# Attention with expert-choice routing in float32 on one core: fewer waits on TensorE, partial logits behind the next batch's scores, x2 and picked kept in 8 KB rows

## The chip, the core and the metric

The kernel runs on one core of a Trainium2 chip. The metric is the device time in microseconds of one execution, the median over repeated runs. A change of some 0.5% (11 us here) is about what such a measurement can tell from no change.

## The reference

32 batches of 256 tokens of width 512 go through a cross attention (16 heads of 32, keys and values from a context of the same shape, weights and bias per projection, layer norm ahead of the queries) and then through a feed-forward stage in which each of 32 experts picks its tokens.

```python
x = x + tanh(g_xattn) * attention(layernorm(x), ctx, ctx)            # 16 heads, softmax over 256 keys
logits = layernorm(x) @ gate_w.T + gate_b                            # (32, 256, 32 experts)
probs = softmax(logits, axis=tokens)
vals, idx = top 8 tokens of each expert and batch
merged = sum over the 8 tokens of vals * token                       # one row for each batch and expert
h = gelu([merged, 1] @ w1[e]);  o = [h, 1] @ w2[e]                   # w1: 513 x 2048, w2: 2049 x 512, 32 experts
out = zeros; out[idx] += vals * o
x = x + tanh(g_ffn) * out
```

## The kernel before

There is no scheduler: every engine's program is written out by hand, and the order of the work is the order of the code, held together by semaphores. `after(engine, semaphore, count)` is a wait; an instruction takes its waits with it, more of them become instructions of their own.

**Attention and routing** (`attention_and_routing`) is a software pipeline over batches. Every engine runs `step(b, g, k)` for b = -2 to 33, where b = 4 g + k; b = 8 to 27 is a hardware loop whose body holds four batches, the rest is written out (`run_batches`). A step has four slots, s = 0 to 3, one for each group of four heads (n = 4 b + s). In step b TensorE works on several batches at once:

- `scores(n)` into the PSUM tile S (24 products in 32-row array tiles), VectorE's `take_max` of it (rawmax, then mx in two parts, L566 to L573), the transposes of mx back into S (L796), ScalarE's copy mxT, and `turned_scores(n)`, the scores again, turned and less their maximum. ScalarE exponentiates them into pT (L508, `expd`), GpSimd adds pairs of its key tiles (L375, `paired`).
- `weigh(n-1)`: the values weighed by pT (L722, 16 records) and the softmax's sums from pairs (L726, 8 records) into O. ScalarE and VectorE normalise (L488, L491, L578 to L584, `o_norm`), ScalarE copies the high half of oT and GpSimd subtracts to get the low half (L369, `o_lo`).
- `project_v` and `project_qk` for batch b + 1 or b (L681, L673), `project_o(b-1, t)` for the two token tiles (L689; both in slot 1, t = 0 ahead of mx's transposes and t = 1 at the slot's end), each product as three float32r products of high and low halves.
- transposes of ct (slot 1) and of the normed xt (slot 2) of batch b + 2 (L658), of x2 of batch b - 1 (slot 3, L664), all through the one PSUM bank M. From x2T come the partial logits (L833), which ScalarE copies to lg_parts (`part_out`) and `fold` sums (L790).
- every fourth step (k = 1) the routing of four batches: softmax over tokens, the top 8 on VectorE, then L840, L848 and L856 on TensorE with ScalarE copies between them.

VectorE adds the residual (`add_residual`, L560, `x2_sum`) and makes the norms. SyncE stores x2 to the output tensor (L345) and later loads x of batch b + 1 into the same row buffer xr; GpSimd adds `res_bias` to it (L380). picked, 128 x 256 for four batches, goes to `picked_scratch` (L384), merged to `merged_scratch` (L392).

**The drain**: steps b = 32 and 33 have no scores left. They hold weigh of the last slot, both project_o of batch 31, its norm, logits and routing.

**Experts and combine** (`experts_and_combine`): 32 experts, 8 MB of weights each, come in 1 MB pieces with rows of 8 KB into a ring of 16 slots (L107). A slot is loaded again when the expert that used it is through. Of the ring, 14 slots are filled during the last steps. At the end x2 is loaded over the ring in 16 pieces (`load_x`, L123), pk from picked_scratch (L913), and outs (L917); TensorE spreads the experts' rows over the tokens (L1045), VectorE adds (L992), and ScalarE's queue stores the output (L957).

Of the kernel before, what the change touches and what calls it, by code (L numbers as in the profile page):

```python
# [21 lines left out]
P = 128  # L22
# [87 lines left out]
class Joint:  # L110
# [16 lines left out]
def attention_and_routing(nc, sh, w1, w2, x, ctx, g_xattn, wq, bq, wk, bk, wv, bv, wo, bo, gate_w, gate_b, out,  # L127
                          merged_dram, picked_dram):
    st = ExitStack()
    with st:  # L130
# [190 lines left out]
        def _(sp):  # L321
# [7 lines left out]
            def step(b, g, k):  # L329
# [188 lines left out]
        def _(dve):  # L518
# [68 lines left out]
            def step(b, g, k):  # L587
                attn, prep, fin, late, ahead = stages(b)
                routing = routes(b, k)
                for s in range(HB):  # L590
# [9 lines left out]
                    if s == 2 and ahead:  # L600
                        low_half_T(b + 2, 0, xT[:, k % 2], xT_hi, xT_lo)
                    if s == 1 and fin:
                        add_residual(b - 1, (k - 1) % 2, 0)
                    if s == 2 and fin:
                        add_residual(b - 1, (k - 1) % 2, 1)
                        after(dve, x2_sum, 2 * b)
# [44 lines left out]
        def _(pe):  # L651
# [15 lines left out]
            def project_qk(n, c, bank, par):  # L667
                after(pe, xT_lo, 2 * (n + 1))
                after(pe, cT_lo, 2 * (n + 1))
# [7 lines left out]
            def project_v(n, t, par):  # L677
                after(pe, cT_lo, 2 * (n + 1))
# [38 lines left out]
            def weigh(n, s, par):  # L717
                after(pe, expd, EX * (n + 1))
                after(pe, o_norm, n)
# [4 lines left out]
                for c in range(HB):  # L724
                    after(pe, paired, EX * n + c // 2 + 1)
# [4 lines left out]
            def step(b, g, k):  # L730
                attn, prep, fin, late, ahead = stages(b)
                routing = routes(b, k)
                last_use = isinstance(b, int) and b >= B - 1
                q = (k - 2) % GB
                for s in range(HB):
                    n = HB * b + s
                    bb, ss = before(b, s)
                    if attn:
                        after(pe, qk_lo, n + 1)
                        after(pe, expd, EX * n)  # L740
                        scores(n, s)

                    if s == 1 and ahead:
# [3 lines left out]
                        elif late:  # L747
                            after(pe, lg_out, b - 1)
                        else:
# [325 lines left out]
```

## Time and profile before

| | |
|---|---|
| runs | 2275.24 us median of 3 (2272.94 to 2281.95) |
| the profiled execution | 2274.66 us, of which the trace's span is 2273.0 |
| busy | TensorE 1915.5 us (84%), VectorE 1116.4, ScalarE 804.4, GpSimd 530.4 |
| DMA | 386.42 MB, mean 170 GB/s |
| granted TensorE clock | 0.91 of 2.4 GHz over the span |

Matmul records overlap, as products are pipelined: a group's time from its first start to the next group's first start is what counts, not the sum of its records. In rows of the timeline the first number is the start in microseconds from the span's start, the second the time to the group's last end, and brackets hold the engine's idle time before the group and who ended it. PEld rows are weight loads of TensorE. Forms such as 32*128 or 128*32 are the rows and columns of the array that a product uses.

### The profile page before, as it was taken

Reading aid. Unit: us, or ns where it says so; the run is one execution under the profiler, and the core shown is the slowest. Engines: PE = TensorE matmul, PEld = TensorE weight load, DVE = VectorE, ACT = ScalarE, POOL = GpSimd, SP = SyncE. Lnnn points to the kernel's source line nnn. Section 1 sums busy time; section 2 is a strip of 40 time slices with the busy share of each in tenths; the row PEclk is TensorE's granted clock in tenths of the full one; section 3 lists DMA queues with packets and bytes.
Section 4 is the critical chain, followed back from the end, with each engine's and each line's share of the span. In section 5 each row is a group of like instructions: output and inputs, shape, how many; then the busy total and the mean of one; then the engine's idle time right before and its main releaser. Section 6 shows DMA issues by size and latency. Waiting matters only on the chain. (4 is left out here: it accounts for less than half of the span.)

```text
span 2273.0 us, 47738 instructions
## 1 busy us (share of the span) xinstructions
PE 1915.5 (84%) x19070; PEld 1265.5 (56%) x19070; DVE 1116.4 (49%) x2125; ACT 804.4 (35%) x1601; POOL 530.4 (23%) x519
## 2 busy tenths in 40 slices
PE   5999999999999999999999999976766666666665
PEld 3777777777777777777777777752211111211132
DVE  4577667766677676766766667641100000000034
ACT  3455555545445555545545554441000000000000
POOL 0234323433333333332333333330000000000000
PEclk7999999999999999999999999987978788787765
DMA  4111111111112111211111111157999999999999
GB/s 133 36 48 57 48 46 48 57 50 43 41 47 74 40 39 55 66 40 45 48 40 61 50 39 39 45 228 271 422 422 423 422 422 422 423 422 422 422 352 394
DMA packets 96214, 386.42 MB, mean 170 GB/s; under 512 B 9101, under 2 KB 10125, under 8 KB 63086
## 3 DMA queue, kind: packets, MB, share of 16 engines
q1 hardware_dynamic: 84614, 359.96, 40.8%
q10 hardware_dynamic: 8704, 16.78, 1.9%
q0 software_dynamic: 2688, 6.82, 0.8%
q8 instruction: 141, 2.31, 0.4%
q14 instruction: 67, 0.55, 0.1%
HBM read 344.99 MB, written 38.40 MB: 169 GB/s over the span
## 5 line engine op out<-in xcount | busy, mean ns | idle before, releaser
L566 DVE TENSOR_REDUCE rawmax<-S 128x8 f32<-128x2048 f32 x128 | 293.1, 2290 | 228.5 <-PE S L698 228.5
L375 POOL TENSOR_TENSOR pairs<-pT 128x512 f32<-128x512 f32 x256 | 329.4, 1308 | 63.4 <-ACT pT L508 63.4
L369 POOL TENSOR_TENSOR oT<-o_n,oT 128x256 fp32r<-128x256 f32 x128 | 95.4, 746 | 958.6 <-ACT oT L402 958.6
L1022 PE MATMUL OP<-ring,hT 128*32 128x512 f32 x1024 | 179.3, 864 | 158.5 <-DMA ring<-L_ffn_w_in 155.3
L508 ACT ACTIVATE pT<-S 128x1024 f32<-128x1024 f32 x256 | 248.4, 1022 | 39.7 <-PE S L713 38.4
L673 PE MATMUL A<-xT,w_q 128*128 128x256 f32 x1536 | 220.2, 294 | 1.4 <-DVE xT L545 1.4
L673 PE MATMUL A<-cT,w_k 128*128 128x256 f32 x1536 | 206.5, 284 | 0.0
L689 PE MATMUL A<-w_o,oT 128*128 128x512 f32 x768 | 202.1, 413 | 1.3 <-POOL oT L369 1.3
L673 PEld LDWEIGHTS A<-xT,w_q 128*128 128x128 f32 x1536 | 194.6, 193 | 14.7 <-DVE xT L545 1.8
L673 PEld LDWEIGHTS A<-cT,w_k 128*128 128x128 f32 x1536 | 195.4, 194 | 0.0
L1022 PEld LDWEIGHTS OP<-ring,hT 128*32 128x32 f32 x1024 | 44.8, 152 | 269.0 <-issue 264.9
L681 PE MATMUL A<-w_v,cT 128*128 128x512 f32 x768 | 193.2, 400 | 0.0
L977 DVE COPY part<-OP 128x512 f32<-128x512 f32 x32 | 22.1, 691 | 346.7 <-PE OP L1025 346.7
L947 ACT ACTIVATE o<-FP 32x512 f32<-32x512 f32 x32 | 18.8, 587 | 455.8 <-PE FP L1029 455.8
L689 PEld LDWEIGHTS A<-w_o,oT 128*128 128x128 f32 x768 | 144.1, 194 | 37.4 <-POOL oT L369 1.7
L681 PEld LDWEIGHTS A<-w_v,cT 128*128 128x128 f32 x768 | 140.1, 189 | 31.3 <-issue 0.2
L413 ACT ACTIVATE qk<-A,bqk 128x256 fp32r<-128x256 f32 x256 | 107.0, 468 | 131.8 <-PE A L673 131.8
L578 DVE TENSOR_TENSOR close<-O,guess 128x256 f32<-128x256 f32 x128 | 54.0, 422 | 197.4 <-ACT guess L491 197.4
L933 POOL DMA_DIRECT2D outs_scratch<-o x30 | 15.0, 499 | 574.7 <-ACT o L947 574.7
L709 PE MATMUL S<-qk 32*128 32x256 f32 x3072 | 142.7, 296 | 0.7 <-ACT mxT L402 0.7
L698 PE MATMUL S<-qk 32*128 32x256 f32 x3072 | 127.0, 295 | 14.5 <-issue 8.0
L722 PE MATMUL O<-pT,v 128*32 128x256 f32 x2048 | 138.8, 388 | 0.0
(136 smaller groups left out, 2700.7 us busy)
## 6 DMA issues: line engine op xcount, KB each, us to landing
ring<-L_ffn_w_in SPq DMA_DIRECT2D x256, 1024.0 KB, 26.3
xt<-x_in SPq DMA_DIRECT2D x32, 512.0 KB, 4.2
ct<-ctx_in SPq DMA_DIRECT2D x32, 512.0 KB, 3.6
xr<-x_in SPq DMA_DIRECT2D x32, 512.0 KB, 3.5
y_out<-xr SPq DMA_DIRECT2D x32, 512.0 KB, 5.0
xr<-y_out SPq DMA_DIRECT2D x16, 1024.0 KB, 23.3
y_out<-xr ACTq DMA_DIRECT2D x32, 512.0 KB, 15.8
outs_scratch<-o POOLq DMA_DIRECT2D x30, 64.0 KB, 5.0
```

The source lines that it names most:

```text
L369: nc.gpsimd.tensor_tensor(oT[:, 1, ss, :], o_n[:, ss % 2, :], oT[:, 0, ss, :], ALU.subtract).then_inc(o_lo, 1)
L375: nc.gpsimd.tensor_tensor(pairs[:, 2 * a:2 * a + 2, :], pT[:, 2 * a:2 * a + 2, 0, :], pT[:, 2 * a:2 * a + 2, 1, :], ALU.add).then_inc(pair ...
L413: last = nc.scalar.activation(qk[:, 2 * kind, c, :], bank[:, T * kind:T * kind + T], ACT.Identity, bias=bqk[:, 2 - kind, c:c + 1])
L508: nc.scalar.activation(pT[:, 2 * a:2 * a + 2, :, :].rearrange("p h c t -> p (h c t)"), S[:, 2 * a:2 * a + 2, :].rearrange("p h n -> p (h n)"),
L566: nc.vector.reduce_max(rawmax[:], S[:].rearrange("p c (q t) -> p c q t", q=TT), axis=AX.X, negate=True).then_inc(maxed, 1)
L673: last = mm(bank[:, T * kind:T * kind + T], w[:, hw, kk, P * c:P * c + P], src[:, ha, kk, :], start=(i == 0 and kk == 0), stop=(i == 2 and ...
L681: last = mm(A[0][:, :], cT[:, par, ha, kk, P * t:P * t + P], w_v[:, hw, kk, :], start=(kk == 0 and i == 0), stop=(kk == KC - 1 and i == 2))
L689: last = mm(A[t][:, :], oT[:, ha, kk, P * t:P * t + P], w_o[:, hw, kk, :], start=(kk == 0 and i == 0), stop=(kk == KC - 1 and i == 2))
L698: last = mm(S[:, c, T * qt:T * qt + T], qk[r, hq, s, P * qt:P * qt + P], qk[r, 2 + hk, s, :], start=(i == 0), stop=(i == 2), skip_group_ch ...
L709: mm(S[:, c, T * kt:T * kt + T], qk[r, 2 + hk, s, P * kt:P * kt + P], qk[r, hq, s, :], start=(i == 0), stop=False, skip_group_check=True)
L722: mm(O[32 * c:32 * c + 32, 0:T], v[:, par, kt, DK * (HB * s + c):DK * (HB * s + c) + DK], pT[:, c, kt, :], start=(kt == 0), stop=(kt == TT ...
L1022: last = mm(OP[n][B * c:B * c + B, :], hT[:, n, s, B * c:B * c + B], ring[:, PER * n + KC + c, D * s:D * s + D], start=(s == 0), stop=(s = ...
```

## The change

Four things are edited.

**1. Waits on TensorE.** A wait that another wait of TensorE implies is dropped in the steady steps and kept only in the first two and last steps (`edge`). `project_o` waits once, at t = 0, for all four `o_lo` of the batch, where it waited for one at each quarter. The wait for `paired` moves from inside `weigh` to a place ahead of the mx transposes of the same slot, and there covers both pairs.

**2. Partial logits** move from the end of slot 3 of step b - 1's work to behind the first scores of the next step (slot 0), and lose their wait on x2T_out in the steady steps.

**3. VectorE**: in slot 1 and 2 two pairs of operations change places (the low half of the transposes behind the low half of qk, and behind add_residual).

**4. Scratches.** x2 goes to an own tensor `x2_scratch` [16, 128, 2, 2, 512], stored in rows of 4 KB and loaded in rows of 8 KB, where it went to the output tensor in rows of 2 KB. `picked_scratch` becomes [128, 8, 256], stored in rows of 1 KB and loaded in rows of 8 KB, where it was loaded in rows of 1 KB.

```diff
-    def load_x(self, sp, out, slot, done):
-        sp.dma_start(self.xr[:, 2 * slot:2 * slot + 2, :, :].rearrange("p b t n -> p (b t) n"),
-                     out[2 * slot:2 * slot + 2].rearrange("b (t p) n -> p (b t) n", p=P)).then_inc(done, 16)
+    def load_x(self, sp, x2_dram, slot, done):
+        sp.dma_start(self.xr[:, 2 * slot:2 * slot + 2, :, :], x2_dram[slot]).then_inc(done, 16)
...
-                    sp.dma_start(out[b - 1].rearrange("(t p) n -> p t n", p=P),
+                    sp.dma_start(x2_dram[2 * g + (k - 1) // 2, :, (k - 1) % 2, :, :],
...
-                        pool.dma_start(picked_dram[g - 1], picked[:]).then_inc(p_out, 16)
+                        pool.dma_start(picked_dram[:, g - 1, :], picked[:]).then_inc(p_out, 16)
...
+                    if s in (1, 3) and prep:
+                        low_half_qk(b + 1, s - 1, A[1])
                     if s == 1 and ahead:
                         low_half_T(b + 2, 0, cT[:, k % 2], cT_hi, cT_lo)
-                    if s in (1, 3) and prep:
-                        low_half_qk(b + 1, s - 1, A[1])
...
             def project_o(n, t):
+                if t == 0:
+                    after(pe, o_lo, HB * n + HB)
                 for kk in range(KC):
-                    after(pe, o_lo, HB * n + kk + 1)
...
             def weigh(n, s, par):
-                after(pe, expd, EX * (n + 1))
-                after(pe, o_norm, n)
...
                 for c in range(HB):
-                    after(pe, paired, EX * n + c // 2 + 1)
...
-                last_use = isinstance(b, int) and b >= B - 1
+                edge = isinstance(b, int) and (b < 2 or b >= B - 2)
...
+                    if s == 0 and late:
+                        if edge:
+                            after(pe, x2T_out, 2 * (b - 1))
+                        for c in range(KC):
+                            last = mm(M[E * c:E * c + E, 0:T], gwT[:, c, :], x2T[:, c, :], start=True, stop=True,
+                                      skip_group_check=True)
+                        last.then_inc(part_mm, 1)
...
+                    if attn if s >= 1 else fin:
+                        after(pe, paired, EX * (HB * bb + ss + 1))
+                    if attn:
                         for qt in range(TT):
                             last = turn(S[:, 0, P * qt:P * qt + P], mx[:, qt, :], ident[:])
                         last.then_inc(max_mm, 1)
                     if attn if s >= 1 else fin:
-                        after(pe, v_out, 2 * (bb + 1))
+                        if edge:
+                            after(pe, v_out, 2 * (bb + 1))
+                            after(pe, expd, EX * (HB * bb + ss + 1))
+                            after(pe, o_norm, HB * bb + ss)
...
-                    if s == 3 and fin:
-                        after(pe, x2T_out, 2 * b)
-                        for c in range(KC):
-                            last = mm(M[E * c:E * c + E, 0:T], gwT[:, c, :], x2T[:, c, :], start=True, stop=True,
-                                      skip_group_check=True)
-                        last.then_inc(part_mm, 1)
```

TensorE in the loop, slot 1 of a step with project_o(b-1, 0), before (rows without an operand set a register or only wait; the names in brackets are the semaphores):

```order
L36 REGISTER_ALU [waits v_out]
L689 MATMUL A<-w_o,oT 128x512 [waits o_lo]
L689 MATMUL A<-w_o,oT 128x512 x2
L36 REGISTER_ALU
L689 MATMUL A<-w_o,oT 128x512 [waits o_lo]
L689 MATMUL A<-w_o,oT 128x512 x2
L689 MATMUL A<-w_o,oT 128x512 [waits o_lo]
L689 MATMUL A<-w_o,oT 128x512 x2
L689 MATMUL A<-w_o,oT 128x512 [waits o_lo]
L689 MATMUL A<-w_o,oT 128x512 x2
L796 MATMUL S<-ident,mx 128x128 [waits max_lo]
L796 MATMUL S<-ident,mx 128x128
```

and now:

```order
L687 MATMUL A<-w_o,oT 128x512 [waits o_lo]
L687 MATMUL A<-w_o,oT 128x512 x11
L36 REGISTER_ALU
L810 MATMUL S<-ident,mx 128x128 [waits paired,max_lo]
L810 MATMUL S<-ident,mx 128x128
L718 MATMUL O<-pT,v 32x256 x8
L721 MATMUL O<-pairs,ones_wide 32x256 x4
```

The three later waits for o_lo are gone, and so are weigh's (before, its first value product waited for o_norm, expd and v_out and its sums for paired); paired stands ahead of L810 (L796 before).

TensorE from the end of slot 3 into slot 0 of the next step, before:

```order
L673 MATMUL A<-xT,w_q 128x256 [waits cT_lo,xT_lo,qk_lo]
L673 MATMUL A<-xT,w_q 128x256 x11
L673 MATMUL A<-cT,w_k 128x256 x12
L833 MATMUL M<-x2T,gwT 32x256 [waits x2T_out]
L833 MATMUL M<-x2T,gwT 32x256 x3
L36 REGISTER_ALU [waits qk_lo]
L698 MATMUL S<-qk 128x256 [waits expd]
L698 MATMUL S<-qk 128x256 x23
L36 REGISTER_ALU
L681 MATMUL A<-w_v,cT 128x512 [waits cT_lo,v_out]
L681 MATMUL A<-w_v,cT 128x512 x11
L790 MATMUL M<-lg_parts,fold 32x256 [waits part_out]
```

and now:

```order
L671 MATMUL A<-xT,w_q 128x256 [waits qk_lo]
L671 MATMUL A<-xT,w_q 128x256 x11
L671 MATMUL A<-cT,w_k 128x256 x12
L36 REGISTER_ALU
L696 MATMUL S<-qk 128x256 [waits expd]
L696 MATMUL S<-qk 128x256 x23
L744 MATMUL M<-x2T,gwT 32x256 x4
L678 MATMUL A<-w_v,cT 128x512 x12
L801 MATMUL M<-lg_parts,fold 32x256 [waits part_out]
```

The partial logits stand behind the scores instead of ahead of them, and neither they nor project_v wait.

TensorE in the drain, step 32, weigh of the last slot and the two project_o of batch 31, before:

```order
L790 MATMUL M<-lg_parts,fold 32x256 [waits part_out]
L722 MATMUL O<-pT,v 32x256 [waits o_norm,expd,v_out]
L722 MATMUL O<-pT,v 32x256 x7
L726 MATMUL O<-pairs,ones_wide 32x256 [waits paired] x4
L689 MATMUL A<-w_o,oT 128x512 [waits o_lo,x2_sum]
L689 MATMUL A<-w_o,oT 128x512 x2
L689 MATMUL A<-w_o,oT 128x512 [waits o_lo]
L689 MATMUL A<-w_o,oT 128x512 x2
L689 MATMUL A<-w_o,oT 128x512 [waits o_lo]
L689 MATMUL A<-w_o,oT 128x512 x2
L689 MATMUL A<-w_o,oT 128x512 [waits o_lo]
L689 MATMUL A<-w_o,oT 128x512 x2
```

and now:

```order
L801 MATMUL M<-lg_parts,fold 32x256 [waits part_out]
L718 MATMUL O<-pT,v 32x256 [waits expd,o_norm,v_out,paired]
L718 MATMUL O<-pT,v 32x256 x7
L721 MATMUL O<-pairs,ones_wide 32x256 x4
L687 MATMUL A<-w_o,oT 128x512 [waits o_lo,x2_sum]
L687 MATMUL A<-w_o,oT 128x512 x11
L687 MATMUL A<-w_o,oT 128x512 [waits x2_sum,qk_lo]
L687 MATMUL A<-w_o,oT 128x512 x11
```

The value products of weigh wait for paired too, and no product of project_o runs before the fourth o_lo.

## Rows read from the trace of the kernel before

**Rows 1.** Busy by stage: stretch, length, PE, PEld, DVE, ACT, POOL, clock, DMA share, GB/s

```profile
60.00:1440.00 1380.00, 1326.97 (x15279) 1029.00 (x15281) 939.46 (x1774) 698.01 (x1405) 471.55 (x431) 0.99 0.15 48
...
1560.00:2100.00 540.00, 357.49 (x2232) 105.06 (x2236) 45.62 (x111) 35.35 (x58) 13.47 (x27) 0.81 1.00 417
```

**Rows 2.** Timeline of TensorE in one batch of the loop

```profile
700.75 3.00 PE L681 MATMUL A<-w_v,cT 128*128 128x512 f32 x12
...
704.60 1.07 PE L722 MATMUL O<-pT,v 128*32 128x256 f32 x16
...
717.99 3.08 PE L689 MATMUL A<-w_o,oT 128*128 128x512 f32 x12
```

**Rows 3.** Timeline of TensorE, slot 2 of a routing batch

```profile
684.87 1.69 PE L673 MATMUL A<-xT,w_q 128*128 128x256 f32 x12
686.39 1.60 PE L673 MATMUL A<-cT,w_k 128*128 128x256 f32 x12
687.83 0.60 PE L856 MATMUL M<-ident,merged 128*128 128x128 f32 x4
```

**Rows 4.** Timeline of TensorE in the expert stage, L1005 to L1008

```profile
2144.17 0.20 PEld L1005 LDWEIGHTS HP<-ring,m 128*32 128x32 f32 x4 [0.23 <-issue]
...
2145.03 0.20 PEld L1005 LDWEIGHTS HP<-ring,m 128*32 128x32 f32 x4 [0.23 <-issue]
...
2146.06 1.06 PE L1008 MATMUL HP<-biases,pick 32*32 32x512 f32 x8
```

**Rows 5.** Timelines around project_o(0): four batches, GpSimd and TensorE

```profile
114.66 0.73 POOL L369 TENSOR_TENSOR oT<-o_n,oT 128x256 fp32r<-128x256 f32 x1 [7.86 <-ACT oT L402]
...
115.31 0.95 PE L689 MATMUL A<-w_o,oT 128*128 128x512 f32 x3
...
617.46 0.73 POOL L369 TENSOR_TENSOR oT<-o_n,oT 128x256 fp32r<-128x256 f32 x1 [11.41 <-ACT oT L402]
...
617.63 3.04 PE L689 MATMUL A<-w_o,oT 128*128 128x512 f32 x12
...
710.95 0.72 POOL L369 TENSOR_TENSOR oT<-o_n,oT 128x256 fp32r<-128x256 f32 x1 [8.49 <-ACT oT L402]
...
711.56 3.06 PE L689 MATMUL A<-w_o,oT 128*128 128x512 f32 x12
711.63 2.53 POOL L375 TENSOR_TENSOR pairs<-pT 128x512 f32<-128x512 f32 x2
...
714.45 0.20 PEld L796 LDWEIGHTS S<-ident,mx 128*128 128x128 f32 x2 [0.26 <-DVE mx L573]
...
1357.93 0.73 POOL L369 TENSOR_TENSOR oT<-o_n,oT 128x256 fp32r<-128x256 f32 x1 [8.98 <-ACT oT L402]
...
1358.57 0.48 PE L689 MATMUL A<-w_o,oT 128*128 128x512 f32 x1
```

**Rows 6.** Waits from 60 to 1500: who for whom, us, times, longest

```profile
PE S L796 <- DVE mx L573: 24.4, 36, 2.2
```

**Rows 7.** Timeline of TensorE in the drain

```profile
1508.95 0.44 PE L796 MATMUL S<-ident,mx 128*128 128x128 f32 x2 [4.14 <-DVE mx L573]
...
1530.48 0.63 PE L726 MATMUL O<-pairs,ones_wide 128*32 128x256 f32 x4 [0.59 <-POOL pairs L375]
...
1534.67 3.77 PE L689 MATMUL A<-w_o,oT 128*128 128x512 f32 x15 [1.26 <-POOL oT L369]
```

**Rows 8.** Busy time by stretch in the drain, columns as in the first group

```profile
1511.00:1513.00 2.00, 2.00 (x32) 1.28 (x28) 0.30 (x1) 1.10 (x4) 0.00 (x0) 0.50 1.01 414
```

**Rows 9.** DMA of 1600 to 2100, of 2186 to 2198, of 2206 to 2250

```profile
DMA packets 29572, 211.06 MB, mean 422 GB/s; under 512 B 3602, under 2 KB 3602, under 8 KB 4018
...
DMA packets 2009, 3.86 MB, mean 321 GB/s; under 512 B 147, under 2 KB 147, under 8 KB 2006
...
DMA packets 9145, 17.93 MB, mean 407 GB/s; under 512 B 406, under 2 KB 406, under 8 KB 9142
...
q1 hardware_dynamic: 4573, 9.09, 53.2%
```

More of the change, by code:

```diff
@@ L605, in step @@
                         add_residual(b - 1, (k - 1) % 2, 1)
+                    if s == 2 and ahead:
+                        low_half_T(b + 2, 0, xT[:, k % 2], xT_hi, xT_lo)
+                    if s == 2 and fin:
                         after(dve, x2_sum, 2 * b)
@@ L677, in project_v @@
             def project_v(n, t, par):
-                after(pe, cT_lo, 2 * (n + 1))
                 for kk in range(KC):
@@ L746, in step @@
                             after(pe, r_tout, g)
-                        elif late:
-                            after(pe, lg_out, b - 1)
-                        else:
+                        elif edge:
+                            if late:
+                                after(pe, lg_out, b - 1)
                             after(pe, xT_lo, 2 * (b + 2))
@@ L759, in step @@
                         after(pe, n2_out, 2 * b)
-                        if ahead:
-                            after(pe, xT_lo, 2 * (b + 3))
-                        else:
-                            after(pe, xT_lo, 2 * B)
+                        if edge:
+                            after(pe, xT_lo, 2 * (b + 3) if ahead else 2 * B)
+                        if not ahead:
                             after(pe, lg_out, b - 1)
@@ L769, in step @@
                     if s == 0 and attn:
-                        after(pe, v_out, 2 * b + 1)
+                        if edge:
+                            after(pe, v_out, 2 * b + 1)
+                            after(pe, cT_lo, 2 * (b + 1))
                         project_v(b, 1, k % 2)
                     if s == 1 and fin:
-                        if attn:
+                        if edge and attn:
                             after(pe, v_out, 2 * (b + 1))
-                        else:
+                        elif edge:
                             after(pe, x2_sum, 2 * (b - 1))
@@ L778, in step @@
                     if s == 2 and prep:
-                        if fin:
+                        if edge and fin:
                             after(pe, x2_sum, 2 * (b - 1) + 1)
-                        else:
+                        elif edge:
                             after(pe, v_out, 2 * (b + 1))
+                        if edge:
+                            after(pe, xT_lo, 2 * (b + 2))
                         project_qk(b + 1, 1, A[0], (k + 1) % 2)
                     if s == 3 and prep:
-                        after(pe, qk_lo, HB * (b + 1) + 2)
+                        if edge or not fin:
+                            after(pe, qk_lo, HB * (b + 1) + 2)
                         project_v(b + 1, 0, (k + 1) % 2)
@@ L815, in step @@
                             after(pe, qk_lo, HB * (b + 1))
+                        if edge:
+                            after(pe, xT_lo, 2 * (b + 2))
+                            after(pe, cT_lo, 2 * (b + 2))
                         project_qk(b + 1, 0, A[1], (k + 1) % 2)
                     if s == 1 and fin:
-                        if prep:
+                        if edge and prep:
                             after(pe, qk_lo, HB * (b + 1) + 1)
-                        else:
+                        elif edge:
                             after(pe, qk_lo, HB * B)
@@ L844, in step @@
                             after(pe, cT_lo, 2 * (b + 3))
-                        after(pe, r_tout, g)
+                        if edge:
+                            after(pe, r_tout, g)
                         for t in range(TT):
@@ L853, in step @@
                             after(pe, xT_lo, 2 * (b + 3))
-                        after(pe, r_mout, g)
+                        if edge:
+                            after(pe, r_mout, g)
                         for c in range(KC):
@@ L922, in _ @@
                 for slot in range(PER * n, PER * n + KC):
-                    jt.load_x(sp, out, slot, piece_in[slot])
+                    jt.load_x(sp, x2_dram, slot, piece_in[slot])
                 sp.wait_ge(o_mm, E - 1 + n)
                 for slot in range(PER * n + KC, PER * n + PER):
-                    jt.load_x(sp, out, slot, piece_in[slot])
+                    jt.load_x(sp, x2_dram, slot, piece_in[slot])
         @block.gpsimd
```

38 lines of the change are left out of this document (21 added, 17 removed).

## The prediction

> **What bounds the kernel now.** I read the busy time by stage first [rows 1]. From 60 to 1440 us TensorE is busy for 1327 of 1380 us at 0.99 of its full clock, while VectorE has 939 and ScalarE 698: this attention stage goes by TensorE. From 1560 to 2100 us the DMA engines are busy all the time (1.00, 417 GB/s) and TensorE for two thirds: the expert stage goes by the weights' bytes. The DMA view of the end [rows 9] shows the engines still at 407 GB/s while x2 is reloaded and the output stored. Between them lies a drain [rows 7] in which the last batches go through one engine after another. The weights can't hide it: a ring slot is free only once expert 0 has run. So time saved in attention, drain or tail adds up one for one.
>
> Next I read the TensorE timeline of one batch, to see what the removed waits cost. Three comparisons decide it.
>
> *Waits without a change of array shape* [rows 3]. In a routing batch the twelve cT products start at 686.39 and the transposes of merged, which have two waits ahead of them (xT_lo, r_mout), start at 687.83: 1.44 us, 12 x 0.12. The xT products before them, reached from the 32-row products, took 686.39 - 684.87 = 1.52. So two satisfied waits cost nothing visible, and a change of array shape (128*128 from 32*128) about 0.1 us at its head.
>
> *A change of shape without a wait* [rows 4]. In the expert stage L1008 (32*32) follows L1005 (128*32) without any wait. Quartets of L1005 load every 0.43 us (2144.17 to 2145.03 is two), yet L1008 starts 1.03 after the quartet of 2145.03, two steps and 0.17. The loss is there with no semaphore.
>
> *Waits inside a product* [rows 2]. project_v of s=0 takes 3.00 us for 12 matmuls; project_o(1), of the same sizes and also with a shape change at both ends, but with three more waits inside, takes 3.08. Those three waits cost at most 0.08 us.
>
> So nearly all of the waits that the change removes sit on satisfied semaphores at places where the array changes shape anyway. What the row shows is a price of about 0.1 us at each side of a shape change, waits or none [rows 3, 4]. The Trainium skill (TensorEngine Tiling (Array Packing), Key Properties) says that changing the tiling mode drains TensorE; by it these gaps stay when the waits go. If instead the gaps belonged to the waits, the sum would be that of rival A below.
>
> **The change, part by part.**
>
> 1. *Waits dropped on TensorE.* Per batch all head waits go from four weigh calls, both project_v, project_o(1) and two project_qk; priced at 0 by rows 3 and 4. The inner waits of project_o(1) go: -0.08 x 31 batches = -2.5 us (bounds 0 and -2.5; I take it whole, as the matmuls are alike). This product lies between two TensorE-bound points, so the gain counts.
>
> 2. *project_o(0) waits once, for the fourth o_lo.* Before, it waited for one o_lo a quarter. GpSimd finishes the fourth (L369) at 710.95 + 0.72 = 711.67, and TensorE starts L689 at 711.56 [rows 5]: now it must start 0.11 + about 0.05 later. This holds in 22 batches: the first (GpSimd to 115.39, TensorE at 115.31) and the last (1358.66, 1358.57) show the same; in five of these 22, at the loop's return, the gap is 618.19 against 617.63, 0.56. In routing batches o_lo is early. What is late next: L796, whose weight load stood waiting for VectorE's mx (0.26) at 714.45, on the same GpSimd chain (pairs, then mx). That load is 714.45 - 711.67 = 2.78 after the fourth o_lo. Now TensorE gets there 0.05 + 12 matmuls later, and the 12 took 714.45 - 711.56 = 2.89, of which inner waits and the late mx some 0.1: +0.06. 22 x 0.06 = +1.3 us. Bounds: 0, and the full lateness, 17 x 0.16 + 5 x 0.6 = +5.7. I take +1.3, since the stall overlaps one that exists.
>
> 3. *paired ahead of L796 in place of inside weigh.* In the slot of [rows 5] GpSimd's pairs (L375) end at 714.16 and L796 loads at 714.45, after mx. 0; it would cost as soon as pairs came 0.3 later.
>
> 4. *Partial logits after the next scores.* Same eight matmuls, same number of shape changes; the scores start 0.6 earlier, but mx of s=0 isn't what ends a wait there. lg_parts has the whole project_v (3.00) [rows 2] for its copy. 0; without that cover, the copy's own time a batch.
>
> 5. *VectorE's swaps.* The first cT half comes some 0.8 later (two qk operations first); the second transposes stand behind weigh (1.07 for its value products alone [rows 2]), so there is cover. 0; without it 0.8 a batch in this slot. TensorE's largest stall, 24.4 us in 36 times at L796 behind mx [rows 6], stays: neither its GpSimd predecessor nor its VectorE one moves relative to project_o(1).
>
> 6. *The drain* [rows 7]. At b=32 the value products of weigh ran before the second pair was there, and only its last four ones products from 1530.48. Now all wait for it: the 16 value products (1.07 [rows 2] less 0.2 of overlap) fall on the path, +0.9. Then project_o(31) had done nine of its 24 products when it stopped for the fourth o_lo until 1534.67; 15 were left. Now all 24 come after it: nine at 3.00/12, +2.2, less 0.1. That is +3.0 at full clock. TensorE would then idle for some 3.6 us ahead; after the 4.14 us idle before 1508.95 [rows 7] the granted clock was 0.50 at 1511 to 1513 [rows 8]. A stretch of such a clock over the 24 products of project_o costs as much again as it lasts: about +1.5. I take +4.5; bounds +3.0 and +7.
>
> 7. *x2 store.* Half the rows, 4 KB each, hidden as before behind a batch (the x2 row buffer is needed a batch later). picked's store in 1 KB rows: the last leaves before the drain's routing products run. 0; without that cover, the few hundred ns of a longer landing.
>
> 8. *The tail* [rows 9]. x2 now comes in 8 KB rows, as the weights do. Mixed with stores the engines moved 407 GB/s in 2 KB rows; the weights 422 in 8 KB rows. The load queue q1 had 9.09 MB of 17.93 in 44 us, half; kept up over the some 58 us of the mix that is 12 MB of x2 beside stores: 12,000 x (1/407 - 1/422) = -1.0 us. Before the stores start, from 2186 to 2198, the loads moved 3.86 MB, where 422 would give 5.06: 1.2 MB or -2.9 us, if the row size is the reason. picked in 8 KB rows, 1 MB: -0.4. Together -4.3; only the mixed part and picked, -1.4. I take -3.3. The Trainium skill (DMA: Bandwidth & Descriptors, Why small descriptors are slow) gives a fixed overhead of about 3 cycles a packet on 32-byte beats; my estimate from it is 67/64 against 259/256 cycles, 3.4% of the 41 us that 16.8 MB need, -1.4 us; the mixed rate agrees (407 against 422 is 3.6%), the slow stretch from 2186 to 2198 doesn't.
>
> Sum: -2.5 + 1.3 + 4.5 - 3.3 = 0.0. The profiled execution took 2274.66 us (span 2273.0), 0.6 below the runs' median 2275.24. I predict 2275 us. Bounds within this case: -2.5 + 0 + 3.0 - 4.3 = -3.8, and 0 + 5.7 + 7 - 1.4 = +11.3.
>
> **Rivals.**
>
> *A: the gaps belong to the waits.* Then four weigh, project_v(s=0), project_o(1) and project_qk(s=2), seven heads, lose 0.1 on each side: 1.4 us x 31 = -43 us, 2232. For it: every shape change inside attention has a wait beside it. Against: rows 3 and 4.
>
> *B: a shifted order frees the mx stall.* If VectorE's mx gets ahead of GpSimd in s=2, most of 24.4 us goes [rows 6]: with the rest 2253. For it: the two meet within a fraction of a microsecond. Against: both start from the end of project_o(1), which shifts them alike.
>
> *C, slower: the single o_lo wait.* Place: head of project_o(0), in 22 batches and the drain. If the delay isn't absorbed at L796 and the clock falls: +5.7 + 7 with a tail gain of 1.4 only: 2286. It decides once it costs over 0.5 us a batch. For it: o_lo is late in 22 of 31 batches. Against: the margin is 0.11 in 17 of them.
>
> *D: it does nothing,* since no removed wait ever held TensorE: within the forecast's range.
>
> **How the numbers follow.** 0.5% (11.4 us) is about what a measurement can tell from no change. Forecast with D 0.74, A 0.11, B 0.06, C 0.09. The forecast's own range is 2271 to 2286. To reach the faster cases until two in ten are out, I go down to 2253, rival B, and up to 2286. Faster 0.16, same 0.75, slower 0.09.
>
> **What would show it.** Right: a batch period unchanged to 0.1 us; project_o(1) near 3.00 us; L689 of s=1 starting just after L369 ends; shape-change gaps as before; L796 of s=2 still waiting some 0.7 for mx; the drain longer by 3 to 7 us; 422 GB/s wherever x2 is loaded alone, and loads ending well before the stores. Wrong: a batch shorter by 0.5 us or more (A, B), longer by 0.5 (C), or a tail shorter by far more than 4 us.

## The result: 1.06% slower, and most of it where the loop returns

| | before | after |
|---|---|---|
| median of 5 runs | 2275.24 us (2272.94 to 2281.95) | 2300.47 us (2295.29 to 2306.27) |
| the profiled execution | 2274.66 us | 2306.27 us |
| span of the trace | 2273.0 | 2304.6 |
| granted TensorE clock | 0.91 | 0.90 |

The ratio is 1.0106, with a 95% interval of 1.0081 to 1.0131. The forecast was 2275, with a range up to 2286, so the change cost 25 us that the sum did not hold.

The two traces, laid side by side at the first scores of each batch and at the borders of the stages, give the place of every microsecond (first starts of rows, in us of the span):

| stretch | before | after | change |
|---|---|---|---|
| start to batch 8 | 420.1 | 419.3 | -0.8 |
| batches 12, 16, 20, 24, the first after each return of the loop | 44.73, 44.72, 44.72, 46.28 | 50.52, 49.34, 49.96, 49.87 | +19.2 |
| the other batches from 8 to 30 | 882.5 | 886.0 | +3.4 |
| batch 31 to its last scores | 32.6 | 34.1 | +1.5 |
| drain: last scores to the first expert product | 45.0 | 51.3 | +6.3 |
| experts: to the last output product | 620.3 | 621.0 | +0.7 |
| tail: to the end | 92.0 | 93.2 | +1.3 |

A batch without routing takes 44.26 before and 44.37 after. The routing batches take 49.2, 50.8 or 52 in either kernel; that scatter makes up the rest of the third line and the fourth, and it is part of what sets two executions of one kernel several us apart. Batch 24 before (46.28) stands 1.56 above its neighbours, as batch 12 does in two of the runs below; what makes it is open. Against 44.72 for each, the four returns of the changed kernel take 20.8 more.

The stages themselves look as before. This is the busy time by stage of the changed kernel, the columns as in [rows 1]; over a stretch of attention 30 us longer, at a clock of 0.98 in place of 0.99, and the same 417 GB/s behind it:

```profile
60.00:1470.00 1410.00, 1347.36 (x15376) 1041.71 (x15378) 943.86 (x1779) 703.59 (x1412) 472.63 (x433) 0.98 0.14 47
1590.00:2130.00 540.00, 358.14 (x2232) 104.45 (x2236) 45.34 (x110) 34.99 (x58) 13.47 (x27) 0.81 1.00 417
```

The list of TensorE's waits over the whole execution (us in total, times, longest) has one long row, of those over 6 us, that more than doubled. Before:

```profile
PE S L698 <- issue: 8.0, 4, 2.3
```

After:

```profile
PE S L696 <- issue: 17.4, 8, 3.1
```

"issue" is idle time that no semaphore ended. Four times, once at each return of the loop, became eight times. The timeline of TensorE at the first return, before:

```profile
603.41 0.64 PE L833 MATMUL M<-x2T,gwT 128*32 128x256 f32 x8
605.89 0.98 PE L698 MATMUL S<-qk 32*128 32x256 f32 x24 [1.84 <-issue]
606.81 3.01 PE L681 MATMUL A<-w_v,cT 128*128 128x512 f32 x12
```

and after:

```profile
601.97 1.60 PE L671 MATMUL A<-cT,w_k 128*128 128x256 f32 x12
605.40 0.51 PE L696 MATMUL S<-qk 32*128 32x256 f32 x8 [1.83 <-issue]
608.35 1.23 PE L696 MATMUL S<-qk 32*128 32x256 f32 x16 [2.45 <-issue]
609.51 1.08 PE L744 MATMUL M<-x2T,gwT 128*32 128x256 f32 x8
610.52 3.78 PE L678 MATMUL A<-w_v,cT 128*128 128x512 f32 x8
```

The first gap is the same. A second one stands *inside* a product whose matmuls have no waits, behind 8 of its 24, in all four returns (2.45, 2.72, 3.08, 2.76 us). The products behind it are slower as well: eight of project_v's twelve take 3.78, where [rows 2] has 3.00 for all twelve. The stretches 608 to 610 and 610 to 613 show why, at a granted clock of 0.54 and 0.50; before, every stretch from 603 to 613 had 1.00. After:

```profile
608.00:610.00 2.00, 1.65 (x24) 1.14 (x24) 0.37 (x1) 0.00 (x0) 0.00 (x0) 0.54 0.00 0
610.00:613.00 3.00, 3.00 (x14) 2.00 (x7) 2.93 (x5) 0.38 (x1) 0.00 (x0) 0.50 0.00 0
```

Before:

```profile
608.00:610.00 2.00, 2.00 (x11) 1.29 (x9) 1.93 (x5) 0.06 (x1) 0.00 (x0) 1.00 0.00 0
```

In the DMA view the only transfers of that time (600 to 612) are the engines' own instructions. On the queue q8 they come in packets of 16 KB. From 602 to 607, around the return, there are two of them in either kernel. Before:

```profile
q8 instruction: 2, 0.03, 2.4%
```

After:

```profile
q8 instruction: 2, 0.03, 3.1%
```

The first of the two starts 2.65 us ahead of the first scores in the kernel before and 3.00 us ahead of them in the changed one, the second 0.47 and 0.56 us behind their start. So the return fetches as much in either kernel; what can differ is how soon TensorE needs what the second packet brings. The second gap ends 1.4 us after that packet has landed.

That gave the theory to test, called F below: TensorE's instructions come in blocks; the branch back has to fetch the block of its target (first gap), and if a block ends close behind the target, the next, fetched after it, isn't there yet (second gap). In TensorE's program ahead of the loop the change took out 100 instructions that only waited, and moved the last 16 of the partial logits (matmuls and weight loads) behind the loop's top: 116 in all, and so moved the loop's top to some 18 instructions ahead of a block's end.

The drain of the changed kernel, timeline of TensorE, which answers to [rows 7]:

```profile
1531.62 0.69 PE L810 MATMUL S<-ident,mx 128*128 128x128 f32 x2 [4.14 <-DVE mx L572]
...
1553.85 1.94 PE L718 MATMUL O<-pT,v 128*32 128x256 f32 x16 [2.35 <-POOL pairs L374]
1555.56 1.08 PE L721 MATMUL O<-pairs,ones_wide 128*32 128x256 f32 x8
1560.31 6.92 PE L687 MATMUL A<-w_o,oT 128*128 128x512 f32 x22 [3.67 <-POOL oT L368]
```

### The profile page after: what moved, and what is told of

It reads as the page before. It is cut to its first block and busy times, and to the rows that moved or that the text cites. A ratio compares the mean times of both kernels' runs of the same rounds, so it can differ in the third digit from the quotient of the medians.

```text
span 2304.6 us, 47196 instructions
## 1 busy us (share of the span) xinstructions
PE 1920.9 (83%) x19070; PEld 1272.1 (55%) x19070; DVE 1116.8 (48%) x2125; ACT 806.8 (35%) x1601; POOL 528.5 (23%) x519
## 5 line engine op out<-in xcount | busy, mean ns | idle before, releaser
L671 PEld LDWEIGHTS A<-xT,w_q 128*128 128x128 f32 x1536 | 194.0, 193 | 14.6 <-DVE xT L544 1.8
L678 PE MATMUL A<-w_v,cT 128*128 128x512 f32 x768 | 197.9, 408 | 0.0
L1045 PEld LDWEIGHTS OP<-ring,hT 128*32 128x32 f32 x1024 | 44.7, 151 | 269.7 <-issue 265.6
```

What stands on the lines that cost most here:

```text
L671: last = mm(bank[:, T * kind:T * kind + T], w[:, hw, kk, P * c:P * c + P], src[:, ha, kk, :], start=(i == 0 and kk == 0), stop=(i == 2 and ...
L678: last = mm(A[0][:, :], cT[:, par, ha, kk, P * t:P * t + P], w_v[:, hw, kk, :], start=(kk == 0 and i == 0), stop=(kk == KC - 1 and i == 2))
L1045: last = mm(OP[n][B * c:B * c + B, :], hT[:, n, s, B * c:B * c + B], ring[:, PER * n + KC + c, D * s:D * s + D], start=(s == 0), stop=(s = ...
```

## Experiments on the place of the loop

Each of these five adds instructions that only count up a semaphore of their own, on TensorE ahead of its first batch. Every ratio, here and below, is to the kernel before as it ran in the same series (medians 2273.9 to 2277.1 us).

```diff
         def _(pe):
+            for _ in range(116):
+                pe.sem_inc(passed_pe, 1)
             mm, turn = nc.tensor.matmul, nc.tensor.transpose
```

**116 of them in the changed kernel.** Expected:

> The changed kernel with 116 semaphore increments added on TensorE ahead of its first batch, so that the top of its hardware loop comes back to the distance from the program's start that it had before the change. All else is as in the changed kernel. Theory F (a second stall at each return of the loop, because a block of TensorE's instructions ends some 18 instructions behind the loop's top): the gap of 2.4 to 3.1 us inside the first scores product goes, the lengths of batches 12, 16, 20 and 24 fall from 49.3 to 50.5 back to 44.7 to 46.5, and the time falls by about 19 us, to 2281 (2277 to 2285). Rival M (the time at the return is due to the moved partial logits or to the single o_lo wait): nothing changes, 2300. Rival N (noise of where a program lies, by no rule): anything between.

Measured: 2295.15 us, ratio 1.009 (1.0055 to 1.0124). The mechanism came as F says, the time did not. The returns' batches take 44.84, 44.83, 44.83 and 44.85, 20.3 us less than after. But the first scores start at 75.45 in place of 62.02: the added instructions stand on a path that I had thought idle. Each takes 0.15 us (TensorE's idle time ahead of its first transposes of ct is 19.80 us with 116 of them and 35.51 with 216); the first two dozen pass while TensorE waits there for ct anyway, 5.6 us in the changed kernel. -20.3 + 13.4 is -6.9, and the medians say -5.3. Its first return, TensorE:

```profile
620.50 0.98 PE L698 MATMUL S<-qk 32*128 32x256 f32 x24 [1.65 <-issue]
621.41 0.64 PE L746 MATMUL M<-x2T,gwT 128*32 128x256 f32 x8
```

**140 of them in the kernel before** (256 less 116). Expected:

> The kernel before with 140 semaphore increments added on TensorE ahead of its first batch (256 less 116), so that the top of its loop lies, in blocks of 256, where that of the changed kernel lies. No wait, no order and no scratch is changed. Theory F: a second gap of 2.4 to 3.1 us appears inside the first scores product of each of the 4 returns of the loop, after about 8 of its 24 matmuls, and the time rises by about 19 us, to 2294 (2289 to 2299). Rival M: the kernel before keeps its 2275, within 2 us.

Measured: 2310.92 us, ratio 1.0142 (1.0107 to 1.0177). The kernel before, with every wait and the old order, gets the second gap, behind 7 matmuls (2.56, 2.67, 2.38 and 2.13 us), and its returns' batches take 50.39, 49.50, 49.31 and 49.19: +17.9 against its own trace without the pads. The rest of its 37 us is 16.7 of the pads at the start, and scatter. Its steady batch stays at 44.27. First return:

```profile
621.93 0.50 PE L700 MATMUL S<-qk 32*128 32x256 f32 x7 [2.10 <-issue]
624.99 1.23 PE L700 MATMUL S<-qk 32*128 32x256 f32 x17 [2.56 <-issue]
```

So the moved logits and the single o_lo wait are not the cause: 116 fewer and 140 more, which lie 256 apart, bring the same gap at the same place, behind 8 and behind 7 matmuls. With packets of 16 KB that is 64 bytes an instruction.

**8 and 216 of them in the changed kernel.** Expected:

> The changed kernel with 8 semaphore increments added on TensorE ahead of its first batch. Theory F: the second gap at each return stays, but moves 8 instructions nearer to the loop's top, so from behind the 8th of the 24 matmuls of the first scores to behind the 4th (each has a weight load of its own); the time is that of the changed kernel within 3 us, about 2300. Rival M: the gap stays where it is or isn't bound to a matmul. Rival N: no forecast for the place.

> The changed kernel with 216 semaphore increments ahead of its first batch, 40 short of a whole block of 256: the block's end moves 40 instructions further behind the loop's top, from the 18th to about the 58th, behind the whole of the first scores product (24 matmuls and as many weight loads). Theory F: the gap inside the scores goes; there is 1.5 us more of work ahead of the block's end, so the second gap, now behind the scores, shrinks by about that to 1 to 1.5 us, and the clock may not fall. Time 2284 to 2294, a value between those of 0 and of 116. Rival M: 2300 and the gap where it was.

Measured: with 8, 2301.96 us, ratio 1.0108 (1.0077 to 1.014), and the gap behind the 4th matmul in all four returns. With 216, 2329.34 us, ratio 1.0234 (1.0203 to 1.0265), 29.2 of it the pads' own time at the start; the gap stands behind the 28th matmul, 20 later for 40 instructions, and it shrank to 1.72, 1.51, 1.39 and 1.38 us; the returns' batches take 46.9 to 48.5. That time missed its range, 2284 to 2294, in the main because I had left out what the pads cost; without their 29.2 us it would still be 2300, 6 above the range, while the profiled execution (2322.18) would be in it. What sets the median of four above that execution stays open. Place and size of the gap are as forecast. With 8:

```profile
606.28 0.39 PE L698 MATMUL S<-qk 32*128 32x256 f32 x4 [1.75 <-issue]
609.22 1.44 PE L698 MATMUL S<-qk 32*128 32x256 f32 x20 [2.55 <-issue]
```

With 216:

```profile
634.52 0.98 PE L698 MATMUL S<-qk 32*128 32x256 f32 x24 [1.74 <-issue]
635.43 0.62 PE L746 MATMUL M<-x2T,gwT 128*32 128x256 f32 x4
637.77 1.07 PE L746 MATMUL M<-x2T,gwT 128*32 128x256 f32 x4 [1.72 <-issue]
```

The Trainium skill (Runtime: NRT & Kernel Launch, Instruction fetch mechanics) says that instructions are refilled in blocks of 16 KiB, 256 of them, fetched ahead only in sequence, and that a taken branch to a target outside the window has to wait for its block; by that the first gap is the rule. It calls crossing a block's border mostly hidden; these runs agree only where the border is far enough behind the branch: none seen at some 158 instructions, 1.4 to 1.7 us at 58, 2.1 to 3.1 at 10 to 18 (distances worked out from the pads and from the matmul behind which the gap stands). The packets on q8 say why: in all 28 returns of the five padded kernels (24 pads below), the kernel before and the changed one, the second packet starts 0.4 to 1.2 us behind the first scores, wherever the block's end lies, and where there is a second gap it ends 1.3 to 1.6 us after that packet has landed. Work that takes longer than that ahead of the block's end hides it.

**24 of them in the changed kernel**, enough to push the block's end ahead of the top. Expected:

> The changed kernel with 24 semaphore increments on TensorE ahead of its first batch: by theory F the block's end passes the loop's top (8 pads moved the second gap from behind 8 matmuls to behind 4, so 18 or more should put it ahead of the top), and the next one then lies some 250 instructions behind it. Theory F: no second gap, batches 12, 16, 20 and 24 at 44.8 to 46 us as with 116 pads, and the pads themselves are nearly free, as 8 were (first scores at 61.2 against 62.0), where 116 delayed them by 13.4 us: time 2281 (2278 to 2286). Rival (a single block's distance isn't all, the 100 pads were what helped): 2300.

Measured: 2282.31 us, ratio 1.0026 (1.0012 to 1.004); returns' batches 44.89, 44.81, 44.87 and 44.83, first scores at 62.88. Two dozen instructions that compute nothing take back 18 of the 25 us:

```profile
606.92 0.99 PE L698 MATMUL S<-qk 32*128 32x256 f32 x24 [1.44 <-issue]
607.84 0.64 PE L746 MATMUL M<-x2T,gwT 128*32 128x256 f32 x8
```

## Experiments on the waits

**o_lo a quarter at a time again**, with the 24 pads:

```diff
             def project_o(n, t):
-                if t == 0:
-                    after(pe, o_lo, HB * n + HB)
                 for kk in range(KC):
+                    if t == 0:
+                        after(pe, o_lo, HB * n + kk + 1)
```

> As a_pad24, and project_o(b-1, 0) waits again for one o_lo a quarter; project_o(b-1, 1) keeps no wait. Theory O (the single wait for the fourth o_lo costs the steady batch 0.11 us and the drain some 2 to 3 us): a steady batch goes from 44.37 back to 44.26 to 44.30, and from the last scores to the first expert product it takes 48.5 to 49.5 us in place of 51.3; the time is 2276 to 2279, 4 to 5 less than that of a_pad24. Rival (the steady batch lost through the moved partial logits or VectorE's swaps): batch stays 44.37 and only the drain moves, 2 to 3 us.

Measured: 2276.07 us, ratio 0.9995 (0.9982 to 1.0009). The steady batch is 44.28 in place of 44.37 and the drain 48.3 in place of 51.9. Both parts of theory O hold, the drain's with 3.6 us where I had expected 2 to 3.

**weigh with its own waits again** as well, 31 pads:

```diff
             def weigh(n, s, par):
+                after(pe, expd, EX * (n + 1))
+                after(pe, o_norm, n)
...
                 for c in range(HB):
+                    after(pe, paired, EX * n + c // 2 + 1)
...
-                    if attn if s >= 1 else fin:
-                        after(pe, paired, EX * (HB * bb + ss + 1))
```

> As a_olo, and weigh has its own waits again (expd and o_norm at its head, paired ahead of each pair's ones products), with none for paired ahead of mx's transposes; 31 pads keep the loop's top where a_pad24 has it. Theory P (waiting for the second pair before the value products is the rest of the drain's loss): the drain falls from 51.3 to 45 to 46 us, the steady batch stays as in a_olo, and the time is 2273 to 2276. Rival (the drain's loss is the o_lo wait alone): the drain is as in a_olo.

Measured: 2272.0 us, ratio 0.9974 (0.9959 to 0.9989), a little below the kernel before. The drain is 45.7. The steady batch stays 44.27. Its drain shows the overlap that the changed kernel had given up: value products ahead of the pairs, nine products of project_o ahead of the last o_lo:

```profile
1532.64 1.16 PE L722 MATMUL O<-pT,v 128*32 128x256 f32 x13
1534.08 0.63 PE L726 MATMUL O<-pairs,ones_wide 128*32 128x256 f32 x4 [0.28 <-POOL pairs L374]
1535.31 0.63 PE L726 MATMUL O<-pairs,ones_wide 128*32 128x256 f32 x4 [0.60 <-POOL pairs L374]
1535.86 2.37 PE L689 MATMUL A<-w_o,oT 128*128 128x512 f32 x9
1539.49 3.76 PE L689 MATMUL A<-w_o,oT 128*128 128x512 f32 x15 [1.26 <-POOL oT L368]
```

**Partial logits back at the end of slot 3**, else as the last one, 15 pads:

```diff
-                    if s == 0 and late:
-                        if edge:
-                            after(pe, x2T_out, 2 * (b - 1))
-                        for c in range(KC):
...
+                    if s == 3 and fin:
+                        after(pe, x2T_out, 2 * b)
+                        for c in range(KC):
...
```

> As a_both, with the partial logits back at the end of slot 3, as before the change; 15 pads keep the loop's top where it was. Theory Z (the move costs and gains nothing, as the prediction has it): steady batch 44.27 within 0.02, batches 11, 15, 19 and 23 within 0.3 of 45.7, time 2272 within 3. Rival (the move gives the 0.5 us by which batches 11, 15, 19 and 23 are shorter in a_both, 45.65 to 45.80, than before, 46.12 to 46.61, as the scores at the loop's return have less queued behind them): these batches go back to 46.1 to 46.6, time 2274.

Measured: 2271.32 us, ratio 0.9977 (0.9959 to 0.9994), no difference to 2272.0 that can be told. The steady batch is 44.25. The rival holds for the batches ahead of a return, though: 46.27, 46.02, 46.11 and 46.10, where the moved logits had 45.65 to 45.80. The move is worth 0.4 us a return; why was not tested. This kernel and the last one lie 5 to 6 us below the kernel before of their own series (2277.1), and the two scratches alone, next, bring nothing that the medians show; what makes up those 5 us stays open.

## Experiments on the scratches and the branch

**The two scratches alone, in the kernel before** (the four lines of load_x, the x2 store, picked's store and load).

> The kernel before with the two scratches of the change alone (x2 in x2_scratch, stored in 4 KB and loaded in 8 KB rows; picked loaded in 8 KB rows). TensorE's program and its place are those of the kernel before. In three of four runs of changed kernels the stretch from expert 31's last output product to the end took 90.2 to 90.6 us against 91.95 and 92.6 with the old scratches (the fourth had 93.2). Theory S (item 8 of the prediction, at half its size): 90.0 to 91.0 us for that stretch, time 2273 to 2274, 0.0 to 0.1% below the kernel before. Rival (the first of the combining products comes later, as outs' rows share the engines with x2's longer ones, and nothing is gained): 92 to 93.5, time as before.

Measured: 2276.96 us, ratio 1.0000 (0.9982 to 1.0018): no gain in time. In the traces there is a small one. From the last output product to the end, the three traced executions with the old scratches took 91.95, 92.6 and 93.65 us, mean 92.7; the eleven with the new ones 89.3 to 93.2, mean 91.1. The parts work against each other: the first combining product comes after 13.4 in place of 12.5 us (means), and from there to the end it takes 77.7 in place of 80.2. The DMA view of the tail (issue to landing, median), before:

```profile
xr<-y_out SPq DMA_DIRECT2D x16, 1024.0 KB, 23.3
y_out<-xr ACTq DMA_DIRECT2D x32, 512.0 KB, 15.8
outs<-outs_scratch SPq DMA_DIRECT2D x4, 480.0 KB, 14.9
```

After:

```profile
xr<-x_scratch SPq DMA_DIRECT2D x16, 1024.0 KB, 38.3
y_out<-xr ACTq DMA_DIRECT2D x32, 512.0 KB, 8.2
outs<-outs_scratch SPq DMA_DIRECT2D x4, 480.0 KB, 30.1
```

The doubled medians of the loads don't mean that they land that much later, for they are issued sooner. SyncE spent 20.37 us on issuing the four loads of outs, behind pk in rows of 1 KB, and now spends 5.19, behind pk in rows of 8 KB (its timeline, before and after):

```profile
2152.67 20.37 SPq L917 DMA_DIRECT2D outs<-outs_scratch  x4
```

```profile
2182.58 5.19 SPq L940 DMA_DIRECT2D outs<-outs_scratch  x4
```

The last of the four lands 7.6 to 9.4 us behind the last output product in the three traces with the old scratches and 7.5 to 11.2 in the others. In every trace TensorE's first combining product starts within 0.2 us of the landing of the last small piece of outs, the one that GpSimd stores for the last expert (at 11.9 to 13.0, and at 12.6 to 14.6). That piece shares the engines with x2's loads; whether their longer rows delay it was not tested apart.

The rate of the mix rose as item 8 of the prediction has it: 407 GB/s before [rows 9], 419 from 2240 to 2270 of the changed kernel, and 421 from 2225 to 2237, where x2 comes almost alone:

```profile
DMA packets 749, 5.05 MB, mean 421 GB/s; under 512 B 72, under 2 KB 72, under 8 KB 153
...
DMA packets 3243, 12.58 MB, mean 419 GB/s; under 512 B 268, under 2 KB 268, under 8 KB 2187
```

The slow stretch went in small part at most. The 321 GB/s of [rows 9] are those of 5 to 17 us behind the last output product; at the same distance, from 2216 to 2228, the changed kernel moves 304, with the two scratches alone it is 328 (2183 to 2195), and the best of the eleven traces has some 370. The means at that distance are 310 with the old scratches and 345 with the new. And once x2 is there, the stores run alone in their 2 KB rows, at 396 GB/s (2275 to 2300):

```profile
DMA packets 620, 3.65 MB, mean 304 GB/s; under 512 B 159, under 2 KB 159, under 8 KB 191
...
DMA packets 5142, 9.91 MB, mean 396 GB/s; under 512 B 304, under 2 KB 304, under 8 KB 5142
```

**TensorE's loop written out**, the last test of F. Once with the waits of a_both restored, once in the kernel before, once in the changed kernel whole; no pads:

```diff
-            run_batches(pe, step)
+            for b in range(-2, B + 2):
+                step(b, b // GB, b % GB)
```

> As a_both without pads, and TensorE's loop written out (all 36 steps in a row, so no branch back; the other engines keep their loops). Theory F: without a taken branch there is neither the first gap nor a second one: the last batch of each turn of the loop (45.65 to 45.80 us in a_both) and the first of the next (44.71 to 44.74) go to the 44.27 of the others, 4 x (1.45 + 0.45) = 7.6 us: time 2264.5 (2261 to 2268), which would be below both kernels. Rival (reading 14,800 instructions in a row stalls somewhere too, since each block has to come from memory anyway): batches over 44.3 elsewhere, 2270 or more.

> The kernel before with TensorE's loop written out, nothing else. Theory F: batches 11, 15, 19, 23 (46.1 to 46.6) and 12, 16, 20, 24 (44.7, one 46.3) go to 44.26: 4 x (2.0 + 0.45) = 10 us less, 2265 (2261 to 2269). If the waits that the change removes are worth nothing in the steady batch, this and a_unroll agree within 3 us. Rival as for a_unroll.

> The changed kernel whole, with nothing restored and no pads, and TensorE's loop written out. Theory F closed: the place of the instructions matters only through the branch back, so batches 11 and 12 go to 44.4 and 44.8, and what is left of the change's loss against the written-out kernel before (2268.4) is the drain (6 us) and the steady batch (22 x 0.11 = 2.4), less the 1 to 2 us of the tail: 2275 (2272 to 2278). Rival (the change itself costs at k = 0, beside the place): batches of k = 0 over 45.5, 2280 or more.

| TensorE's loop written out | time, us | ratio to before (95%) | batches 11, 12 | steady | drain |
|---|---|---|---|---|---|
| waits restored | 2267.19 | 0.9957 (0.9939 to 0.9975) | 44.27, 44.73 | 44.27 | 45.0 |
| kernel before | 2268.37 | 0.9961 (0.9948 to 0.9975) | 44.24, 44.69 | 44.23 | 45.0 |
| changed kernel | 2277.87 | 1.0002 (0.9987 to 1.0017) | 44.39, 44.84 | 44.37 | 51.8 |

No row of "issue" is left among TensorE's waits for the scores. At the place of the first return, with the waits restored:

```profile
601.82 1.48 PE L671 MATMUL A<-cT,w_k 128*128 128x256 f32 x11
603.23 0.98 PE L696 MATMUL S<-qk 32*128 32x256 f32 x24
```

One thing in my expectation was wrong: the 0.45 us that batches 12, 16, 20 and 24 are longer than others stays, so it does not belong to the return; the first gap had been paid in the batch ahead of it (46.12 to 46.61 in the kernel before, 44.24 here). Reading the whole attention stage in a row stalls nowhere. The kernel before and the one with restored waits agree within the scatter: the dropped head waits are worth nothing, also measured this way. They are 9.9 and 8.8 us below the kernel before of their series.

## Why the prediction was wrong, step by step

- **The failed step: the list of parts itself, and item 1's price for it.** It priced instructions by what they wait for and never by where they leave the rest of the program. "Waits dropped on TensorE ... all head waits go ... priced at 0" holds at the engine; the same edit shifted the loop's top by 116 instructions and cost 19.2 us at the returns. A hint stood in the trace: the 1.84 us "issue" gap at L698 after a branch. I had not asked what sets its length. No rival held such a case; rival D ("it does nothing") even rested on waits alone. Rival C had the slower direction and two of the right places, the o_lo wait in 22 batches and the drain, which measured 2.2 and 6.3 where it had 5.7 and 7; with the tail's gain they would have made some 2282, not 2300.
- **Item 1, heads at 0: right.** Steady batches of 44.23 (all waits) and 44.27 (few), both written out. Rival A is dead: the gaps stayed when the waits went, as the Trainium skill (TensorEngine Tiling (Array Packing), Key Properties) would have it. **Inner waits of project_o(1), -2.5: wrong**, the product takes 3.00 to the next one's start where it took 3.01 (middle of ten batches each), so that it is longer than project_v with the waits and without them. What makes it longer stays open.
- **Item 2, +1.3: too small.** It cost 0.10 us a batch, 22 x 0.10 = 2.2. I had let the lateness overlap a 0.26 us stall of L796 [rows 5]. That row is one of weight loads (PEld); the matmuls' own rows show no idle time there, in either kernel, so there was nothing to overlap. Before:

```profile
711.15 0.66 PE L658 MATMUL M<-ident,ct 128*128 128x128 f32 x4
711.56 3.06 PE L689 MATMUL A<-w_o,oT 128*128 128x512 f32 x12
714.46 0.43 PE L796 MATMUL S<-ident,mx 128*128 128x128 f32 x2
```

After:

```profile
717.12 0.66 PE L658 MATMUL M<-ident,ct 128*128 128x128 f32 x4
717.68 3.08 PE L687 MATMUL A<-w_o,oT 128*128 128x512 f32 x12
720.60 0.38 PE L810 MATMUL S<-ident,mx 128*128 128x128 f32 x2
```

From the transposes of ct to project_o it is 0.41 before and 0.56 after; 0.10 of the 0.15 reaches the batch. L810's waits for mx, 24.4 us in 36 times before [rows 6], fell a little, which fits a TensorE that comes later. Over the whole execution it is 30.3 in 38 times before and 28.6 in 33 after; from 60 to 1500 us, after:

```profile
PE S L810 <- DVE mx L572: 22.7, 31, 2.2
```

- **Items 3 to 5 at 0: right in the steady batch** (44.28 with paired ahead of mx's transposes, 44.27 without; 44.25 with the logits back). The logits gain 0.4 us at each return, which I had not foreseen. VectorE's swaps were not tried alone. Rival B is dead.
- **Item 6, +4.5: right in its mechanism, 6.3 measured.** o_lo's part came at its size, 3.6 against 2.1 and 1.5 for the clock. The wait for the second pair cost 2.5, not 0.9: from the second pair to the end of weigh it takes 0.6 us before (4 ones products from 1530.48) and 2.8 after (1553.85 to 1556.64), as the 16 value products also run at half clock (1.94 us), after 2.35 us idle. I had given the clock to project_o alone.
- **Item 7 at 0: right**, by the unchanged batches of b_scratch (44.25). **Item 8, -3.3: about half**, 1.6 by the traces and nothing that the medians can tell. The rate of the mix came as forecast. The term of -2.9 for the stretch of 321 GB/s failed for the most part: it took the row size as the reason, and with rows of 8 KB the stretch at the same place moves 304 in the changed kernel and 345 in the mean, not 422. The main reason stays open.
- Measured sum: 0 + 2.2 + 6.3 - 1.6 + 19.2 = 26.1, against 25.2 between the medians. The first three terms and the fifth are read from the two traces, the tail from the means of all.

## What to carry to other kernels

An edit ahead of a hardware loop, be it only a dropped wait, moves the loop's top against the blocks in which instructions are fetched; look at each return for idle time that no semaphore ended, above all inside a product, and compare with a version that has a few dozen more instructions ahead, before you judge the edit. Where the program allows it, write the loop of the busiest engine out: here that was worth more than the whole change. And a wait that is implied by another is free to drop only as long as the one that stays is not later: a single wait for the last of four, and a wait moved ahead of work that did not need it, both cost where the pipeline drains.

## What the runs showed of the hardware

- A branch back on TensorE costs 1.3 to 2.4 us (once 3.6) ahead of its target's first matmul. A block's end 10 to 18 instructions behind the target adds 2.1 to 3.1 us, at 58 instructions 1.4 to 1.7, at some 158 nothing; with the half clock that follows, the near case is worth 4.5 to 5.7 us a return (49.19 to 50.52 us a batch, where 44.7 to 44.8 is the undisturbed one).
- At every return looked at, an instruction packet of 16 KB starts 2.5 to 3.3 us ahead of the first matmul and the next 0.4 to 1.2 us behind it; TensorE goes on 1.3 to 1.6 us after the second has landed, where it has to wait for it.
- A lone semaphore increment on TensorE took 0.15 us (116 of them: 19.80 us idle ahead of the next matmul; 216: 35.51).
- TensorE was at a granted clock of 1.00 up to the second gap of 2.45 us, and at 0.54 and 0.50, the lower of its two levels (1.2 GHz), for the 5 us behind it.
